# Message passing layer: edge buffer of iteration 0, two loads ahead, later weight fold, first group picked on TensorE

## The edit

The edge rows of iteration 0 get a buffer of their own, `lhs_0`. SyncE loads the edges of groups 0 and 1 of iteration 1 before its loop, ahead of the windows of iteration 0. The two weight-folding matmul groups move from before iteration 1 into it, behind group 2. Picking on TensorE begins with iteration 2, so iteration 1 gathers all 16 of its tiles.

```diff
--- before.py
+++ after.py
@@ -29,7 +29,8 @@
 BR = 128
 HI, LO, SOME, EACH = 0, 32, 64, 96
 PICKED = (1, 3)
-OPENING = 1
+AHEAD = 2
+OPENING = 2
 PIECES = 3
 SPAN = 5
 
@@ -126,6 +127,7 @@
 
         idx = sb("idx", [P, NG, GT], I32)
         lhs = sb("lhs", [P, NG, GT * P])
+        lhs_0 = sb("lhs_0", [P, NG, GT * P])
         cnt_win = sb("cnt_win", [P, NG])
         cnt_use = sb("cnt_use", [P, NG, 2], BF16)
         ident16 = sb("ident16", [P, P], BF16)
@@ -358,12 +360,16 @@
                 return 16 * sum(gathers(k, j) for k in range(i + 1))
             return i * (16 * PC) + 16 * (OPENING * GT - (OPENING - 1) * PC)
 
+        def edge_rows(i):
+
+            return lhs_0 if first(i) else lhs
+
         def load_edges(eng, i, j):
 
             e0 = (i * TILES + j * GT) * P
             eng.dma_start(dstb[DE:P, j, :],
                           dst_flat[0:1, bass.ds(e0, GT * P)].to_broadcast([WIN, GT * P])).then_inc(edges_in[j], 16)
-            eng.dma_start(lhs[0:DE, j, :], efT[:, bass.ds(e0, GT * P)]).then_inc(edges_in[j], 16)
+            eng.dma_start(edge_rows(i)[0:DE, j, :], efT[:, bass.ds(e0, GT * P)]).then_inc(edges_in[j], 16)
 
         def load_base(eng, i, j):
             return eng.value_load(base_i[0:1, bass.ds(i * NG + j, 1)], min_val=0, max_val=N)
@@ -429,7 +435,7 @@
                     if is_picked(i, j + 1):
                         load_sources(i, j + 1)
                     base = load_base(sp, i, j)
-                    if not first(i):
+                    if not first(i) and not (isinstance(i, int) and i == 1 and j < AHEAD):
                         load_edges(sp, i, j)
                     if first(i) and j == 0:
                         sp.wait_ge(pdst_out, 16 * len(STORES))
@@ -442,6 +448,9 @@
             sp.wait_ge(flag_ready, 1)
             bad_v = sp.value_load(flag[0:1, 0:1], min_val=0, max_val=3 * P)
             with sp.If(bad_v == 0):
+                for j in range(AHEAD):
+                    sp.wait_ge(away_ready, j + 1)
+                    load_edges(sp, 1, j)
                 run_iterations(sp, body)
                 block_load(LAST - 1)
                 block_load(LAST, LAST_S)
@@ -601,10 +610,10 @@
 
 
                 act.wait_ge(edges_in[j], i * 32 + 32)
-                nc.scalar.activation(lhs[DE:P, j, :], dstb[DE:P, j, :], ACT.Abs,
+                nc.scalar.activation(edge_rows(i)[DE:P, j, :], dstb[DE:P, j, :], ACT.Abs,
                                      bias=base_col[DE:P, bass.ds(i * NG + j, 1)]).then_inc(away_ready, 1)
                 act.wait_ge(away_ready, i * NG + (j + 1))
-                nc.scalar.activation(lhs[DE:P, j, :], lhs[DE:P, j, :], ACT.Relu, bias=1.0,
+                nc.scalar.activation(edge_rows(i)[DE:P, j, :], edge_rows(i)[DE:P, j, :], ACT.Relu, bias=1.0,
                                      scale=-1.0, accum_out=cnt_win[DE:P, j:j + 1]).then_inc(ohT_ready, 1)
 
             def next_idx(i, j):
@@ -810,7 +819,7 @@
                 pe.wait_ge(window_in[j], 16)
                 pe.wait_ge(ohT_ready, j + 1)
                 for c in range(GT):
-                    mm = nc.tensor.matmul(pre[j][:, c * D:(c + 1) * D], lhsT=lhs[:, j, c * P:(c + 1) * P],
+                    mm = nc.tensor.matmul(pre[j][:, c * D:(c + 1) * D], lhsT=lhs_0[:, j, c * P:(c + 1) * P],
                                           rhs=win[:, j, :], start=False, stop=(c == GT - 1))
                 mm.then_inc(pre_done, 1)
 
@@ -840,6 +849,8 @@
                         picked_rows((j + 1) % NG, HALF, NB).then_inc(pre_done, 1)
                     if near(i, j, 2) and not first(near(i, j, 2)[0]):
                         pre_products(*near(i, j, 2))
+                    if isinstance(i, int) and i == 1 and j == 2:
+                        fold()
                     if j == 3 and closed(i) is not None:
                         node_x(*in_turn(closed(i)))
                         node_bias(*in_turn(closed(i)))
@@ -855,7 +866,7 @@
                 first_rows(NG - 1)
                 for j in range(NG):
                     first_products(j)
-                run_iterations(pe, body, {1: fold})
+                run_iterations(pe, body)
                 node_x(*ENDING)
                 node_agg(*in_turn(LAST - 1))
                 agg_products(FINAL, NG - 1)
```

## The computation

```python
h_src, h_dst = node_features[src], node_features[dst]
msg_in = jnp.concatenate([h_src, h_dst, edge_features], axis=-1)
messages = silu(msg_in @ W1 + b1) @ W2 + b2
aggregated = segment_sum(messages, dst) / clip(count, 1.0)[:, None]
gate_in = jnp.concatenate([node_features, aggregated], axis=-1)
gate, transform = sigmoid(gate_in @ Wg + bg), tanh(gate_in @ Wt + bt)
updated = gate * node_features + (1.0 - gate) * transform
y = layernorm(updated) * gamma + beta
x = layernorm(x + y)
```

## Baseline

| what | before |
|---|---|
| median of 3 runs | 513.56 us (512.8 to 516.19) |
| profiled execution, its own time | 516.41 us |
| its span in the trace | 514.5 us |
| PE busy | 482.9 us (94%), 5796 matmuls |
| VectorE busy | 399.6 us (78%) |
| ScalarE busy | 309.0 us (60%) |
| GpSimd busy | 369.1 us (72%), 378 instructions |
| TensorE clock granted, mean | 0.968 of full speed |
| HBM | 131 GB/s over the span |

### Its profile

How to read it: one execution, slowest core, us unless ns; L and a number is a source line. 1 busy time by engine, 2 the same in 40 slices (tenths; PEclk the granted TensorE clock), 3 DMA queues, 4 the chain that set the end, 5 groups by cost and what they waited for, 6 DMA issues and landing times.

```text
span 514.5 us, 18836 instructions
## 1 busy us (share of the span) xinstructions
PE 482.9 (94%) x5796; PEld 456.6 (89%) x5796; DVE 399.6 (78%) x1262; ACT 309.0 (60%) x806; POOL 369.1 (72%) x378
## 2 busy tenths in 40 slices
PE   5877999999999999999999999999999999999951
PEld 5767999999999999999999999999999999999930
DVE  8674466778787888888788888878888887888775
ACT  3546466566566666566666656666665666667720
POOL 6686567777767777777777777777777777777721
PEclk9897999999999999999999999999999999999965
DMA  7955335454544444454454444445445444544410
GB/s 219 302 163 148 98 105 157 114 137 131 139 117 119 138 139 127 135 136 124 118 140 137 128 135 138 118 122 143 134 126 136 136 116 126 154 120 130 129 27 15
DMA packets 64377, 67.89 MB, mean 132 GB/s; under 512 B 19846, under 2 KB 44381, under 8 KB 64349
## 3 DMA queue, kind: packets, MB, share of 16 engines
q1 hardware_dynamic: 47165, 39.98, 26.0%
q0 software_dynamic: 11776, 24.14, 19.3%
q10 hardware_dynamic: 5408, 3.42, 2.4%
HBM read 62.60 MB, written 4.89 MB: 131 GB/s over the span
## 4 chain that ended last, share of the span: by engine, by line
PE 89%; DMA 4%; SPq 2%; DVE 2%; issue 2%; ACT 0%; POOL 0%; DVEq 0%; POOLq 0%
PE pre L785 40%; PE pre L770 20%; PE pagg L824 18%; PE pagg L828 3%; PE pna L760 3%; DMA w1d<-in_W 2%; PE pnx L742 2%; PE pre L712 1%; DMA win<-pdst_d 1%; DMA src_d<-src 1%; SPq L392 1%; PE pnx L749 1%; SPq L369 0%; PE pre L760 0%; PE pre L813 0%
## 5 line engine op out<-in xcount | busy, mean ns | idle before, releaser
L490 POOL DMA_INDIRECT gath<-psrc_d,idx x352 | 349.8, 994 | 117.2 <-issue 107.4
L785 PE MATMUL pre<-parts,pick 128*128 128x128 bf16 x3600 | 217.3, 219 | 0.0
L785 PEld LDWEIGHTS pre<-parts,pick 128*128 128x128 bf16 x3600 | 207.4, 98 | 5.1
L622 ACT ACTIVATE h<-pre 128x512 f32<-128x512 f32 x104 | 61.6, 593 | 144.6 <-DVE pre L1126 139.2
L770 PE MATMUL pre<-win,lhs 128*128 128x128 f32 x800 | 115.2, 288 | 3.1 <-issue 3.1
L824 PE MATMUL pagg<-onehot,h 128*128 128x64 f32 x832 | 109.8, 276 | 3.3 <-issue 2.2
L824 PEld LDWEIGHTS pagg<-onehot,h 128*128 128x128 f32 x832 | 102.7, 194 | 6.2 <-issue 3.8
L770 PEld LDWEIGHTS pre<-win,lhs 128*128 128x128 f32 x800 | 98.7, 194 | 5.8 <-issue 3.2
L1134 DVE TENSOR_TENSOR pick<-srcb,node_ids 128x640 bf16<-128x640 uint16 x240 | 101.7, 488 | 0.7
L1126 DVE TENSOR_TENSOR pre<-pre,gath 128x512 f32<-128x512 f32 x100 | 62.9, 629 | 18.7 <-PE pre L785 10.6
L604 ACT ACTIVATE lhs<-dstb,base_col 64x512 f32<-64x512 int32 x104 | 73.9, 711 | 5.1 <-DMA lhs<-in_efT 4.5
(11 more groups left out here) (139 smaller groups left out, 343.9 us busy)
## 6 DMA issues: line engine op xcount, KB each, us to landing
dstb<-in_dst_flat SPq DMA_DIRECT2D x100, 128.0 KB
lhs<-in_efT SPq DMA_DIRECT2D x100, 128.0 KB
gath<-psrc_d,idx POOLq DMA_INDIRECT x352
win<-pdst_d SPq DMA_DIRECT2D x104, 32.0 KB
xT_blk<-in_xT SPq DMA_DIRECT2D x25, 64.0 KB
x_all<-in_x SPq DMA_DIRECT2D x25, 64.0 KB
xT_all<-in_xT SPq DMA_DIRECT2D x6, 256.0 KB, 7.3
srcb<-src_d SPq DMA_DIRECT2D x48, 32.0 KB
```

The source lines that it names most:

```text
L490: nc.gpsimd.indirect_dma_start(out=gath[:, j, c, :], out_offset=None, in_=psrc_d, in_offset=bass.IndirectOffsetOnAxis(ap=idx[:, j, c:c + 1 ...
L622: nc.scalar.activation(h[:, j, :, :], pre[j][:, :].rearrange("p (c f) -> p c f", f=D), ACT.Silu).then_inc(h_ready, 1)
L785: mm = nc.tensor.matmul(pre[j][:, PC * D:(PC + 1) * D], lhsT=pick[PICKED.index(j)][:, b, :], rhs=parts[:, k, b, :], start=False, stop=(b = ...
```

## Measured

The kernel now needs 0.91% less time.

The changed kernel took 509.71 us (median of 5 runs, 508.97 to 510.18), against 513.61 us before (5 runs beside it): a ratio of 0.9909, 95% interval 0.9883 to 0.9934. That is 3.9 us less. The profiled execution of the changed kernel has a span of 506.9 us. No execution of the kernel before near its median has a trace of its own.

What follows compares the result with a forecast made beforehand. TensorE looked like the only limit, with GpSimd nearly level at 17.9 us per iteration. Of 9.1 us removed, GpSimd lets at most 6.8 us through, about 4.6 expected: 513.6 - 4.6 = 509.0 us, range 505.5 to 513.0.

Steps and rivals of the forecast that it cites:

- 9.1 us off TensorE: Iteration 1 on TensorE: the change takes away 150 picking matmuls, 9.1 us at 217.3 us for 3600.
- a cap by GpSimd: GpSimd's 338 gathers after iteration 1: gains of 0.9, up to 1.4 and at most 4.5 us, capped at 6.8 us.
- The pause before iteration 2: GpSimd's 3.73 us wait for a sum: gathers may start at 52.2 instead of 53.12 us, 0.9 us gained.
- Small pauses where GpSimd waits were expected to remain.: GpSimd's waits for indices or for a sum persist, so about 4.6 us is gained of the 6.8 us cap.
- TensorE then shows idle time waiting for gathered rows: Sign expected in the changed kernel: TensorE stands idle until gathered rows arrive; no size given.
- The tail moves with the last gather: The work behind the last gather moves with the expected gain of about 4.6 us, from 513.6 to 509.0 us.
- Loads ahead taken as even: Four edge transfers before iteration 0's windows delay first products a little; iteration 1's no longer wait for edges: taken as even.
- The fold only moves: Weight-folding matmuls around iteration 1: they only change place; no gain or loss was counted for them.
- the rival that the prediction named: Early edge loads delay iteration 0's windows and gathers, thin iteration 1 runs at low clock: about 517 us; slower by over 1%, 0.05.

## Looking back

### Why the prediction was right

**The main cause.** Beginning the picks with iteration 2 took 9.4 us of matmuls from TensorE, which set the time of the kernel before, but GpSimd's unbroken line of gathers sets the end of the changed one, so only 3.9 us came out (513.6 to 509.7 us). The number that shows it: with 24 gathers left out of both kernels the change was worth 7.4 us (512.5 to 505.1 us) instead of 3.9, and the changed kernel fell by 4.6 us where the kernel before fell by only 1.2 to 1.4 us. The rest of the 9.4 us went at the start: in those two runs TensorE's first products ended at 40.1 and 43.0 us, behind windows that the early edge loads delay.

**9.1 us off TensorE, and a cap by GpSimd.** The prediction held that only what GpSimd can make good reaches the end, 6.8 us at most and 4.6 us likely: 509.0 us. Measured were 509.7 us. The mechanism is the one that the runs show. The first gather of iteration 2 starts at 51.47 us (52.2 forecast, 53.12 in the traced execution of before), and after it GpSimd's longest wait is 0.3 us. From there to the end of the last gather are 433.2 us, against 438.4 us before. Between the two traces that is 6.9 us, all of the cap; the medians give 3.9 us.

**The cap was read from a long execution.** The pauses that the cap of 6.8 us is added up from come from an execution 2.8 us above the median, with a mean clock of 0.968. It stood 2.76 us for edges and then ran TensorE at the low clock (0.74 from 45 to 58 us), and so GpSimd stood 3.73 us before iteration 2. With 24 later gathers left out and nothing else changed, an execution of the kernel before (511.9 us, clock 0.976) had none of this: GpSimd began iteration 2 at 49.49 us without a pause, earlier than the 51.47 us of the changed kernel. The pause before iteration 2 was no reserve in such executions.

**Small pauses where GpSimd waits were expected to remain.** With this the prediction came down from 6.8 to 4.6 us, and it was wrong in kind: none remained. That the gain still came out near 4 us and not near 6.8 is in part luck. The expected remainder of 2.2 us stood in for something that the prediction did not see, the 2.8 us by which the traced execution was longer than the median that it subtracted from.

**"TensorE then shows idle time waiting for gathered rows".** Right, but only at the end: from 60 to about 476 us TensorE waits nowhere, and it stands 1.00 us and 2.72 us before its sums in the last iteration, where 16 gathers of 1.25 us stand against TensorE's work without picks. From the last picks to the end the changed kernel takes 38.0 us, and 33.5 us with 24 gathers fewer. In the iterations between the two engines run level, 14 gathers in 17.9 us beside 18.0 us of TensorE's work, so GpSimd cannot get ahead for the last one.

**"The tail moves with the last gather".** Nearly: the end hangs on the twelfth of the last 16 gathers, which starts at 478.61 us and lands 2.58 us later. The last four are covered by VectorE's closing work. It changes nothing in the sum.

**Loads ahead taken as even.** Right by its sum, and by the mix of executions: with the loads and the later fold alone the kernel took 514.9 us, against 515.4 us of before beside it (ratio 0.9994, 0.9965 to 1.0023). Against the traced execution of before the first products end 2.1 us later, and in return the pause of 2.76 us and the low clock that followed it are gone. Against the executions of before that ran at the higher mean clock, median 513.5 us, the loads and the later fold cost about 1.4 us; against the others, median 517.4 us, they gain 2.4 us.

**"The fold only moves".** This was the weak step. With the start of the picks moved alone, and the fold and the edge loads left as they were, the kernel took 515.5 us, no faster than before (ratio 1.0026, 0.9997 to 1.0055). In its one trace TensorE came to the fold 2.68 us before the weights were halved and then ran at the low clock; that execution still took 510.35 us, and the ten others, at 514.3 to 517.1 us, had lower mean clocks. This is one half of the rival that the prediction named, a thin iteration 1 at the low clock and about 517 us; its other half, early loads that hold up the gathers, is absent there. With the loads ahead but the fold in its old place the median was 510.1 us, and four runs of ten still took 514 us. The forecast of 509 us rested on parts that it had counted as worth nothing.

### What to carry to other kernels

When the engine that sets the time is relieved, add up the issue time of the next one *with its fixed gaps*: GpSimd was shown as 72% busy, but 0.98 us on average plus a gap of 0.30 us, 14 times, is 17.9 us of an iteration of 18.0. Where removed work had hidden a wait of the same engine (here the picks in front of the fold), that wait comes out in the open, and a thin stretch can cost the clock as well: move what is waited for, or what waits, in the same change. And before the pauses of the one execution with a trace are counted as gain, compare its time and mean clock with the median's: here the largest pause belonged to an execution 2.8 us above it.

### What the runs showed of the hardware

A short stop cost far more than its length. In the changed kernel with the fold put back, TensorE stood 1.54 us before 49.55 us and then was not idle up to 70 us, but the granted clock from 58 to 70 us was 0.58 with PE busy for 12.00 of 12 us; eight f32 matmuls took 2.07 us there and 1.16 us in the changed kernel. That is 1.8 times as long; the two levels, 1.2 and 2.4 GHz, lie a factor of 2 apart. The same kernel went either way: six runs near 509.4 us and four near 514.2 us. What decides between them no run here shows. The kernel before varies in the same way, near 513.4 us at a mean clock of 0.973 or more and near 516 to 517 us below it. The Trainium skill, "TensorE: Matmul & The Clock Gate", section "The HAM clock gate", says that the clock has just these two rates and that the same kernel varies from run to run in when it changes; these runs agree with both. The page puts the penalty of a ramp under 1% of a typical kernel's span; the gap here, 4.8 us of 509.4, is 0.9%, more than the whole gain of the change (3.9 us of 513.6).
